# A feature buffer with the 32 samples of a quadrant innermost, and grams that read it with steps

**Profiler page.** How to read it: one execution, slowest core, us unless ns; L and a number is a source line. 1 busy time by engine, 2 the same in 40 slices (tenths; PEclk the granted TensorE clock), 3 DMA queues, 4 the chain that set the end, 5 groups by cost and what they waited for, 6 DMA issues and landing times.

```text
span 120.4 us, 2030 instructions
## 1 busy us (share of the span) xinstructions
PE 111.9 (93%) x750; PEld 80.7 (67%) x750; DVE 73.0 (61%) x187; ACT 52.6 (44%) x122; POOL 71.9 (60%) x82
## 2 busy tenths in 40 slices
PE   5859999999999999999988999998999996998993
PEld 2224445454545545459987999797998795998790
DVE  6079999999797979402575365823467402357520
ACT  4040225261808052448467264457363495354121
POOL 5777777677777877777767777677777500000000
DMA  2699385847375997221212212121221200000000
GB/s 38 201 408 384 119 282 98 299 105 269 118 255 143 294 282 155 59 50 44 65 46 64 50 44 65 44 65 48 52 59 44 65 8 0 0 0 0 5 0 1
DMA packets 7428, 13.03 MB, mean 108 GB/s; under 512 B 3071, under 2 KB 3583, under 8 KB 7418
## 3 DMA queue, kind: packets, MB, share of 16 engines
q1 hardware_dynamic: 5114, 8.18, 21.6%
q0 software_dynamic: 2304, 4.72, 15.0%
HBM read 12.89 MB, written 0.00 MB: 107 GB/s over the span
## 4 chain that ended last, share of the span: by engine, by line
PE 80%; ACT 6%; DVE 5%; DMA 5%; issue 1%; SPq 1%
PE acc L413 36%; PE dots L444 24%; PE acc L477 8%; PE turn L436 5%; DMA table<-in_tbl 5%; DVE gram L370 4%; ACT feat_t L267 3%; PE dots L502 3%; PE turn L502 2%; PE dots L453 1%; PE dots L513 1%; ACT feat_t L260 1%; ACT gram L276 1%; DVE pairs L386 1%; PE turn L513 1%
## 5 line engine op out<-in xcount | busy, mean ns | idle before, releaser
L242 POOL DMA_INDIRECT raw<-in_tbl,ids_all x72 | 70.4, 978 | 22.6 <-issue 21.6
L370 DVE COPY_PREDICATED gram<-second,dots 27x104 f32<-27x104 int32 x64 | 17.9, 279 | 20.4 <-ACT gram L276 19.8
L444 PE MATMUL dots<-feat_t 128*123 128x108 f32 x256 | 28.8, 273 | 0.9 <-ACT feat_t L267 0.7
L444 PEld LDWEIGHTS dots<-feat_t 128*123 128x123 f32 x256 | 28.1, 187 | 1.7 <-ACT feat_t L267 1.1
L340 DVE TENSOR_SCALAR onehot<-ids_half,row_no 128x512 bf16<-128x512 f16 x64 | 20.0, 383 | 6.1 <-ACT ids_half L256 6.1
L276 ACT COPY gram<-dots 27x112 f32<-27x112 f32 x64 | 15.6, 243 | 16.0 <-PE dots L444 14.8
L260 ACT COPY feat_t<-acc 128x512 f32<-128x512 f32 x8 | 8.5, 1066 | 28.8 <-PE acc L413 28.8
L267 ACT COPY feat_t<-turn 128x512 f32<-128x512 f32 (+1 forms) x20 | 18.8, 982 | 4.4 <-PE turn L436 4.3
L413 PE MATMUL acc<-onehot,table 128*128 128x512 bf16 x64 | 16.6, 406 | 1.7 <-DMA table<-in_tbl 1.7
L413 PE MATMUL acc<-onehot,low 128*128 128x512 bf16 x64 | 15.1, 379 | 0.0
L413 PE MATMUL acc<-onehot,rest 128*128 128x512 bf16 x64 | 15.1, 379 | 0.0
(11 more groups left out here) (41 smaller groups left out, 62.8 us busy)
## 6 DMA issues: line engine op xcount, KB each, us to landing
table<-in_tbl SPq DMA_DIRECT2D x8, 512.0 KB, 4.3
ids_row<-in_ids_t SPq DMA_DIRECT2D x8, 256.0 KB, 4.6
raw<-in_tbl,ids_all POOLq DMA_INDIRECT x72, 2.6
w_pairs<-in_w_pairs SPq DMA_DIRECT2D x1, 756.0 KB
w<-in_W_top SPq DMA_DIRECT2D x1, 512.0 KB
bottom_t<-in_r_t SPq DMA_DIRECT2D x1, 256.0 KB, 8.6
w_bottom<-in_w_bottom SPq DMA_DIRECT2D x1, 256.0 KB
ids_all<-in_ids SPq DMA_DIRECT2D x1, 52.0 KB, 2.2
```

The lines of the kernel that those rows point to most:

```text
L242: nc.gpsimd.indirect_dma_start(out=raw[:, t, f - 1, :], out_offset=None, in_=tables[i], in_offset=bass.IndirectOffsetOnAxis(ap=ids_all[:, ...
L370: last = nc.vector.copy_predicated(gram[own, u * UQ:(u + 1) * UQ, 0:HALF], second[own], dots[u % 2][own, :, s * NF + KC:(s + 1) * NF])
L444: last = nc.tensor.matmul(dots[u % 2][0:GP, i, 0:SG * NF], feat_t[:, t, q].rearrange("d s f -> d (s f)")[:, 0:GP], feat_t[:, t, q, :, 0:NF ...
```

**Old kernel.**

- median of 3 runs: 122.89 us (122.70 to 122.97)
- the profiled execution: 122.18 us, span 120.4 us, granted TensorE clock 1.00
- TensorE matmul, weight load: 111.9 us (93%), 80.7 us (67%)
- VectorE, ScalarE, GpSimd: 73.0 us, 52.6 us, 71.9 us
- chain that ended last, by engine: PE 80%, ACT 6%, DVE 5%, DMA 5%
- largest lines of the chain: PE acc L413 36%, PE dots L444 24%

**Computes.**

```python
e = jnp.stack([tbl_0[ids[:, 0]], ..., tbl_25[ids[:, 25]]], axis=1)          # 512 x 26 x 128
all_emb = jnp.concatenate([r_bottom_output[:, None, :], e], axis=1)         # 512 x 27 x 128
gram = jnp.einsum('bfd,bgd->bfg', all_emb, all_emb)
z = gram[:, _TRIU_I, _TRIU_J]                                               # 512 x 351
h = jnp.concatenate([z, r_bottom_output], axis=1)
h = jnp.maximum(h @ W_top1 + b_top1, 0.0)
h = jnp.maximum(h @ W_top2 + b_top2, 0.0)
y = h @ W_top3
```

**Patch.**

`feat_t` is laid out as tile, sample within the quadrant's four (`s`), feature, quadrant (`q`), instead of tile, quadrant, sample, feature. Every copy into it now writes runs of 32 quadrants (the clearing of the padding features writes longer runs). The grams read the same values in the same order, and their weights and moving columns now lie 32 float32 words, 128 bytes, apart. No wait, order or instruction count changes in the source.

```diff
--- before.py
+++ after.py
@@ -81,7 +81,7 @@
         ids_all = sb("ids_all", [TB, TILES, NTAB], i32)
         raw = sb("raw", [TB, TILES, len(GATHERED), D])
         bottom_t = sb("bottom_t", [D, BATCH])
-        feat_t = sb("feat_t", [D, TILES, NQ, SG, FP])
+        feat_t = sb("feat_t", [D, TILES, SG, FP, NQ])
         gram = sb("gram", [128, NQ, KC])
         pairs = sb("pairs", [TB, KC, FP])
         packed = sb("packed", [TB, KC, NF])
@@ -257,14 +257,14 @@
 
             def copy_lookup(x):
                 act.wait_ge(looked_up, x + 1)
-                nc.scalar.copy(feat_t[:, :, :, :, NGF + x].rearrange("d t q s -> d t s q"),
+                nc.scalar.copy(feat_t[:, :, :, NGF + x, :],
                                acc[x % 2][:].rearrange("d (t s q) -> d t s q", t=TILES, s=SG)).then_inc(lookup_copied, 1)
 
             def copy_group(k):
                 t, g = ALL[k]
                 fs = GROUPS[g]
                 act.wait_ge(turned, k + 1)
-                nc.scalar.copy(feat_t[:, t, :, :, fs[0]:fs[-1] + 1].rearrange("d q s f -> d f s q"),
+                nc.scalar.copy(feat_t[:, t, :, fs[0]:fs[-1] + 1, :].rearrange("d s f q -> d f s q"),
                                turn[k % 2][:, 0:len(fs) * TB].rearrange("d (f s q) -> d f s q", s=SG, q=NQ),
                                ).then_inc(group_copied, 1)
 
@@ -319,7 +319,7 @@
         def _(dve):
 
             def clear_padding(t):
-                nc.vector.memset(feat_t[:, t, :, :, NF:FP], 0.0).then_inc(padding_ready, 1)
+                nc.vector.memset(feat_t[:, t, :, NF:FP, :], 0.0).then_inc(padding_ready, 1)
 
             nc.vector.memset(zeros[:], 0.0).then_inc(zeros_ready, 1)
 
@@ -355,7 +355,7 @@
                 split(x)
 
             dve.wait_ge(bottom_in, 16)
-            nc.vector.tensor_copy(feat_t[:, :, :, :, 0].rearrange("d t q s -> d t s q"),
+            nc.vector.tensor_copy(feat_t[:, :, :, 0, :],
                                   bottom_t[:].rearrange("d (t s q) -> d t s q", t=TILES, s=SG)).then_inc(bottom_ready, 1)
             dve.wait_ge(mask_quadrant, 1)
             for s in range(1, SG):
@@ -442,8 +442,8 @@
                 for i in range(UQ):
                     q = u * UQ + i
                     last = nc.tensor.matmul(dots[u % 2][0:GP, i, 0:SG * NF],
-                                            feat_t[:, t, q].rearrange("d s f -> d (s f)")[:, 0:GP],
-                                            feat_t[:, t, q, :, 0:NF], start=True, stop=True)
+                                            feat_t[:, t].rearrange("d s f q -> d (s f) q")[:, 0:GP, q],
+                                            feat_t[:, t, :, 0:NF, q], start=True, stop=True)
                 last.then_inc(unit_done, 1)
 
             def turn_pairs(t, c):
```

**Effect.** Run time went up by 22.7%.

The kernel with the new layout takes 151.01 us (150.68 to 151.33), against 122.93 us before in the same comparison: a ratio of 1.227 (95% interval 1.221 to 1.233), 28 us slower. Its profiled execution took 151.33 us, with a span of 149.6 us against 120.4.

The account below looks back on a forecast made before the run. TensorE was taken to set the pace where the change acts. Removing its stalls behind copies (0.7 us grams, 0.7 us layer 2, 0.3 us last lookup copy) gave 122.9 - 1.7 = 121.2 us, range 120.4 to 139.

Parts of the forecast that it names:

- the copies get shorter: ScalarE's full group copies into feat_t: from 1072 ns to 0.55 to 0.65 us, some 0.45 us less each.
- only TensorE's stalls behind the copies count: TensorE waits behind copies vanish or nearly: 0.7 us grams, 0.7 us layer 2, 0.3 us last lookup copy; 1.7 us together.
- the slack in the float32 rate: Grams on TensorE: 1.04 ns a column against 0.42 for bf16 lookups, assumed to hide the 128-byte stepped reads.
- unfavourable case: Grams: stepped reads cost TensorE about 1 ns an element, adding 27.6 us, kernel about 149 us; chance of slower 0.41.

**Why the prediction was wrong.**

The main cause of the measured outcome: the grams (the float32 matmuls that multiply a tile's feature vectors with each other) read both operands with steps of 128 bytes, and with one operand stepped its columns came at about 1.73 ns each, slower than the packed pace. The 64 matmuls of a tile rose from about 7.2 to 14.6 us, 29.8 us over the four tiles, all of it on the chain of work that ended last. With nothing but the two reads packed again the kernel took 120.2 us instead of 151.0, and the grams 28.4 us instead of 58.5. By the chains the grams account for 30.1 us of the 31.1 us between the two spans; the other 1.0 us is a later start of the grams.

**That the copies get shorter: right.** A full group copy was forecast to fall from 1072 ns to 550 to 650; it took 590.

**That only TensorE's stalls behind the copies count, 1.7 us: right.** In the trace after no matmul waits for such a copy, and the new copies without the stepped reads gained 2.0 us (122.1 to 120.2 us, 1.6 to 2.5 by the interval), although ScalarE's busy time fell by some 11 us (52.6 to 41.6 us). Reading the gain from the waits of the engine that sets the end, and not from ScalarE's busy time, was sound.

**That the slack in the float32 rate hides the stepped reads: wrong, and it decided the result.** The prediction saw that float32 grams take 1.04 ns a column where packed bf16 lookups take 0.42, and took the difference as room for slower reads. By these figures the room was a factor of 2.5. But a stepped read takes 1.73 ns a column, 4 times the 0.42 that was seen. Rows with nearly that price stood in the same trace on another engine: ScalarE's copies with stepped stores took 1072 ns for 512 elements and 621 ns for 256,

```profile
...
L267 ACT COPY feat_t<-turn 128x256 f32<-128x256 f32 x4 | 2.5, 621 | 1.0 <-PE turn L436 1.0
...
```

so (1072 - 621) / 256 = 1.76 ns an element, against (590 - 378) / 256 = 0.83 ns with packed stores after the change. Set against the 1.04 ns that the grams had, 1.76 ns does not fit. The prediction took that cost as a difference of about 1 ns for its unfavourable case, and never compared the full 1.76 ns with the slack that it relied on.

**That the unfavourable case, stepped reads as dear on TensorE as stepped stores on ScalarE, would come out near 149 us: close (151.0), partly by luck.** It added 1 ns for each of 108 moving columns, 27.6 us in all, and nothing for the weights. In fact both operands slow down, stepped moving columns alone added only 19.4 us, and the weights, with 123 columns, set most of the pace: stepped weights alone held the grams at 54.3 us for the four tiles, stepped moving columns alone at 47.7, both at 58.5, both packed at 28.4. The range given ended at 139 us, short of this case, though a slower kernel had a chance of 0.41. With both operands stepped the runs show "nearly free" (steps of 8 bytes, 30.0 us) and "full price" (steps of 16 bytes, 58.4 us); a step of 12 bytes was not run.

The boundary between 8 and 16 bytes and the equal cost at 16 and 128 fit reads that fetch a short aligned stretch of memory at a time: two float32 words of one stretch in succession would be nearly free, one word from each would not. The Trainium skill, "Advanced Engine Details and Errata", section "Memory Cachelines", describes SBUF in this way, with lines of 16 bytes of which two successive hits are needed for full speed. The runs agree, but for a small rest: 30.0 us at two words to 16 bytes, 1.7 us above the 28.4 us of packed reads, and 58.4 us at one. The Trainium skill, "SBUF — State Buffer", section "Door 1: The DMA port swizzle", puts the free range for float32 at 4; read as a step of 4 words, that does not hold here, since a step of 4 words (16 bytes) already costs the full price, and the measurement decides. That such lines are the mechanism is inferred from where the cost sets in; a limit on the step itself, between 8 and 16 bytes, fits the runs as well, and none separates the two.

Open: why both operands stepped take 4.1 us more over the four tiles than stepped weights alone.

**What to carry to other kernels.**

A layout change moves stepping from one side of a buffer to the other, so price both sides, by elements and by how near each reader is to setting the end. Here 28 ScalarE copies, mostly off the path, gained 2.0 us from packed stores, and 256 matmuls on the path lost 30 us from stepped reads. Look at the size of the step too: at 8 bytes the same reads lost 1.7 us. For a price that no row of the reading engine shows, take the time per element of the nearest stepped access in the trace and compare it with the time per element that the reader has now: 1.76 ns against 1.04 ns would have given the sign here, though the next section shows that such a price need not carry over exactly.

**What the hardware showed beyond that.**

Stepped accesses came out close to each other on two engines: 1.73 ns a column for TensorE's weights and for its moving columns (a whole stretch divided by the columns), and 1.76 ns an element for ScalarE's stores (the difference between two sizes). It is no common price of all engines: VectorE's one copy into feat_t, with the same stepped stores as ScalarE's, took 804 ns for 512 elements, at most 1.57 ns each, and 420 ns after the change.

The grams began at 54.80 us after the change against 53.82 us in the run with both operands packed. The difference arises in the lookups, before ScalarE's first copy into feat_t. Windows of the kernel after (stretch in us, its length, busy time and count of each engine, granted TensorE clock, DMA share, GB/s):

```profile
...
7.00:9.00 2.00, 1.28 (x5) 0.47 (x5) 1.87 (x7) 0.64 (x2) 1.55 (x2) 0.99 1.03 414
9.00:11.00 2.00, 1.58 (x5) 0.35 (x5) 1.97 (x4) 0.00 (x0) 1.39 (x3) 0.50 1.03 383
11.00:13.00 2.00, 2.00 (x7) 0.78 (x8) 2.00 (x4) 0.00 (x0) 1.70 (x2) 0.66 0.99 347
...
```

The granted clock fell to 0.50 for some 3 us, the lower of its two levels (1.2 of 2.4 GHz), after TensorE's matmuls had waited 2.0 us for the first table. With both operands packed they had waited 1.8 us in this place, and the clock stayed at 1.00 in the same windows. The three profiles with this drop (the kernel after, the one with only the weights packed, the one with steps of 8 bytes) begin the grams at 54.80 to 55.22 us, the four without it at 53.74 to 54.00 us. That the drop costs the time between is not shown: of the four runs with both operands packed, the one whose mean granted clock was 0.986 was the fastest (119.82 us). The change does not touch the lookups' matmuls, and why the wait for the first table differs was not looked into.
